# A score stream with six buffers of probabilities, indirect transfers set apart, and side operations at other steps

### Which function is being tuned?

```python
x = layernorm(x + causal_attention(x))   # rotary positions, q @ k.T / sqrt(8), softmax, @ v, @ wo
h = layernorm(x) * ln1_w + ln1_b
x1 = x + full_attention(h)               # no mask
g = layernorm(x1) * ln2_w + ln2_b        # mixture of 8 experts, the best one for each row
e = argmax(g @ gate_w + gate_b)
out = layernorm(x + x1 + gelu(g @ w1[e]) @ w2[e])   # hidden width 512
```

### Which lines change?

`probs` holds three steps (six pairs) in place of two. TensorE's order is now made pair by pair: after two score pairs come the values of all pairs that are three or more behind. Where a side operation is due, it stands after the first score pair of its step, and two score pairs follow it before the next values. Steps for side operations are moved: the turns and downs of the expert rounds have lists of their own, and the fourth down goes from step 51 to 50. The four indirect transfers of rows out are parted by the copies of weights, and the fourth waits for a given exponential; those of the rows back wait for one exponential each, for the first two blocks. The last block sends its rows as before. GpSimd's cuts are written out instead of looped. VectorE takes the sums half a step later in its order.

```diff
+KEPT = 3
...
-UP_AT = (26, 32, 38, 44, 50, 56)
+UP_AT = (26, 32, 38, 44, 49, 55)
+TURN_AT = (30, 36, 42, 48, 53, 59)
+DOWN_AT = (33, 39, 45, 50, 56, 62)
...
-    (13, 14, 16, 18, 20, 22, (25, 26, 29, 30)),
+    (15, 16, 18, 20, 22, 23, (25, 26, 29, 30)),
...
-IN_SHADE = side_order(UP_AT, 5, 7)
-AT_END = side_order(tuple(30 + 6 * r for r in range(ROUNDS)), 8, 13)
+IN_SHADE = side_order(UP_AT, TURN_AT, DOWN_AT)
+AT_END = side_order(*(range(first, first + 6 * ROUNDS, 6) for first in (30, 38, 43)))
...
-        Pr = sb("probs", [P, 2, HG, BLK])
+        Pr = sb("probs", [P, KEPT, HG, BLK])
...
-            def scores(step):
+            def scores(step, p):
 
                 r, t = step["r"], step["t"]
-                for p in range(2):
-                    if 2 * t + p:
-                        pe.wait_ge(exp, 2 * t + p)
-                    for hh in range(2):
-                        rows = slice((2 * p + hh) * ROWS, (2 * p + hh + 1) * ROWS)
-                        last = mm(score_banks(t, p)[:, hh, step["lo"]:BLK],
-                                  KAv[rows, r["g"], step["kt"] * P:(step["kt"] + 1) * P],
-                                  QAv[rows, r["qb"] % 2, r["g"], step["lo"]:BLK])
-                    last.then_inc(S_set, 1)
+                if 2 * t + p:
+                    pe.wait_ge(exp, 2 * t + p)
+                for hh in range(2):
+                    rows = slice((2 * p + hh) * ROWS, (2 * p + hh + 1) * ROWS)
+                    last = mm(score_banks(t, p)[:, hh, step["lo"]:BLK],
+                              KAv[rows, r["g"], step["kt"] * P:(step["kt"] + 1) * P],
+                              QAv[rows, r["qb"] % 2, r["g"], step["lo"]:BLK])
+                last.then_inc(S_set, 1)
...
-                        src = Pr[:, t % 2, h, :].rearrange("k (j o q) -> k j o q", o=2, q=P)[:, first:, odd, :]
+                        src = Pr[:, t % KEPT, h, :].rearrange("k (j o q) -> k j o q", o=2, q=P)[:, first:, odd, :]
...
+            late = []
+
+            def late_values(newest):
+
+
+                closed = False
+                while late and 2 * late[0][0]["t"] + late[0][1] <= newest - 3:
+                    step, p = late[0]
+                    if closed and step["start"] and p == 0 and newest <= 2 * step["t"] + 3:
+                        break
+                    values(step, p)
+                    closed = step["stop"] and p == 1
+                    late.pop(0)
+
+            def run(r, side, freed, old, since):
+
                 keys_there(r)
-                for n, step in enumerate(mine):
-                    pos = r["at"] + n
-                    scores(step)
-                    if n == 0 and old:
-                        values(old[-2], 1)
-                        values(old[-1], 0)
-                    elif n == 1 and old:
-                        values(old[-1], 1)
-                    elif n == 2:
-                        values(mine[0], 0)
-                    if n >= 2:
-                        values(mine[n - 2], 1)
-                        values(mine[n - 1], 0)
-                    if n == TURN_STEP and old and old[-1]["r"]["closes"]:
-                        turn(old[-1]["r"], next((c[1:] for c in reversed(freed) if c[0] < pos), None))
-                    if n == TURN_STEP and r["last"]:
-                        general(r["a"], r["qb"], step["t"] + 1)
-                    for f in side.get(pos, ()):
-                        f()
-                return mine
+                for n in range(r["k1"] - r["k0"]):
+                    step, pos = run_step(r, n), r["at"] + n
+                    turning = n == TURN_STEP and old is not None and old["closes"]
+                    due = turning or pos in side
+                    for p in range(2):
+                        scores(step, p)
+                        late.append((step, p))
+                        since += 1
+                        if since == 1 and due:
+                            if turning:
+                                turn(old, next((c[1:] for c in reversed(freed) if c[0] < pos), None))
+                            for f in side.get(pos, ()):
+                                f()
+                            since, due = 0, False
+                        if n == TURN_STEP and r["last"] and p == 1:
+                            late_values(2 * step["t"] + p)
+                            general(r["a"], r["qb"], step["t"] + 1)
+                            since = 0
+                        if since == 2:
+                            late_values(2 * step["t"] + p)
+                            since = 0
+                return since
...
-                freed = [(7, post_x, n)]
+                freed = [(6, post_x, n)]
...
-                todo = {5: [lambda: post_turn(n - 1)], 7: [lambda: post_project(n - 1)]}
+                todo = {5: [lambda: post_turn(n - 1)], 6: [lambda: post_project(n - 1)]}
...
-            mine = None
+            old, since = None, 0
             for a in (1, 2):
                 for qb in range(NB):
                     pe.wait_ge(q_rows[qb % 2], RDMA * (2 * (a - 1) + qb // 2 + 1))
                     side, freed = side_of(a, qb), freed_in(a, qb)
                     for r in runs_in(a, qb):
-                        mine = run(r, side, freed, mine)
-            values(mine[-2], 1)
-            values(mine[-1], 0)
-            values(mine[-1], 1)
+                        since = run(r, side, freed, old, since)
+                        old = r
+            late_values(2 * (old["t0"] + S // P) + 2)
...
-                    act.wait_ge(pv, 2 * t + p + 5)
+                    act.wait_ge(pv, 2 * (t + LEAD - KEPT) + p + 1)
                     act.wait_ge(S_set, 2 * t + p + 1)
-                    nc.scalar.activation(Pr[:, t % 2, 2 * p:2 * p + 2, lo:BLK], score_banks(t, p)[:, :, lo:BLK],
+                    nc.scalar.activation(Pr[:, t % KEPT, 2 * p:2 * p + 2, lo:BLK], score_banks(t, p)[:, :, lo:BLK],
                                          ACT.Exp, bias=-SHIFT[r["a"]], scale=SCALE).then_inc(exp, 1)
...
-            def cut(t, i):
-
+            def cut(step):
+
+                i = step["lo"] // P
                 for p in range(2):
-                    pool.wait_ge(exp, t * 2 + (p + 3))
-                    pool.sem_inc(cut_seen, 1)
-                    at = Pr[:, i % 2, 2 * p:2 * p + 2, i * P:(i + 1) * P]
+                    pool.wait_ge(exp, 2 * step["t"] + p + 3)
+                    at = Pr[:, step["t"] % KEPT, 2 * p:2 * p + 2, i * P:(i + 1) * P]
                     nc.gpsimd.affine_select(out=at, in_=at, compare_op=ALU.is_ge, fill=0.0, base=0,
                                             pattern=[[0, 2], [1, P]], channel_multiplier=-1).then_inc(cut_done, 1)
 
-            def group(qb, g):
-                for i in range(TB):
-                    cut(g * steps_of(True, qb) + (first_step(1, qb) + qb * TB + i), i)
-
-            def rows_sent(b):
+            def row_out(b, i):
+
+                nc.gpsimd.indirect_dma_start(out=z_sorted, out_offset=bass.IndirectOffsetOnAxis(ap=dest[:, i:i + 1], axis=0),
+                                             in_=zb[:, i, :], in_offset=None).then_inc(m_sent, 16)
+
+            def pace(step):
+
+                pool.wait_ge(exp, 2 * step)
+
+            def experts(b):
 
                 pool.wait_ge(m_dest, b + 1)
                 if b == 0:
                     pool.wait_ge(z_clear, 16 * ROUNDS // 2)
-                for i in range(TB):
-                    nc.gpsimd.indirect_dma_start(out=z_sorted, out_offset=bass.IndirectOffsetOnAxis(ap=dest[:, i:i + 1], axis=0),
-                                                 in_=zb[:, i, :], in_offset=None).then_inc(m_sent, 16)
-
-            def rows_back(b):
-
+                row_out(b, 0)
+                if b == NB - 1:
+                    for i in range(1, TB):
+                        row_out(b, i)
...
+                        if r == 0:
+                            row_out(b, 1)
...
+                    if r == 0 and b < NB - 1:
+                        row_out(b, 2)
+                        pace(first_step(2, b + 1) + 19)
+                        row_out(b, 3)
...
+                    if b < NB - 2:
+                        pace(first_step(2, b + 2) + 1 + i)
...
-                with pool.Fori(0, G) as g:
-                    group(qb, g)
+                for r in runs_in(1, qb):
+                    for i in range(TB):
+                        cut(run_step(r, qb * TB + i))
             for b in range(NB):
-                rows_sent(b)
-                rows_back(b)
+                experts(b)
...
-                    events.append((end + 1, lambda r=r: evac(r)))
+                    events.append((end + 1.5, lambda r=r: evac(r)))
...
-                    due(17)
```

More of the change, by code:

```diff
@@ L114, in first_step, with side_order @@
     return runs_in(a, qb)[0]["t0"] if qb < NB else RUNS[-1]["t0"] + S // P if a == 2 else first_step(2, 0)
[L117 to L121, removed]
+def side_order(up, turn, down):
```

(33 more changed lines are left out.)

### Where does the old version spend its time?

One profiled execution on the slowest core, in us unless ns is written; L12 is line 12 of the kernel. 1 busy time (PEld: TensorE's weight loads), 2 busy tenths in 40 slices (PEclk: granted clock), 3 DMA queues, 4 the chain that ended last, 5 costly groups with the idle time before them and its releaser, 6 DMA issues.

```text
span 972.1 us, 24138 instructions
## 1 busy us (share of the span) xinstructions
PE 847.6 (87%) x9731; PEld 372.8 (38%) x9744; DVE 319.0 (33%) x945; ACT 785.1 (81%) x913; POOL 221.9 (23%) x359
## 2 busy tenths in 40 slices
PE   5689898999999999999989999889999899993361
PEld 2334434344443444333434434434444334442131
DVE  3712614311421034210323322533331543324542
ACT  2468788899999999999989989879989789980630
POOL 4741211111111100000031342033431222331352
PEclk9788999999999999999999999989999989997575
DMA  8974210201110434600100002010000000000101
GB/s 265 280 211 140 88 45 2 88 1 46 45 45 1 101 75 133 173 1 2 45 29 2 2 2 67 7 39 2 2 7 25 12 28 3 2 13 17 38 1 38
DMA packets 34355, 51.58 MB, mean 53 GB/s; under 512 B 4032, under 2 KB 14656, under 8 KB 34240
## 3 DMA queue, kind: packets, MB, share of 16 engines
q1 hardware_dynamic: 32704, 46.30, 16.7%
q0 software_dynamic: 1536, 3.67, 1.3%
HBM read 29.12 MB, written 20.84 MB: 51 GB/s over the span
## 4 chain that ended last, share of the span: by engine, by line
PE 74%; DVE 8%; ACT 8%; issue 4%; DMA 2%; POOL 1%; another core or an unknown queue 1%; POOLq 0%; SPq 0%; ACTq 0%; DVEq 0%
PE ps L475 69%; ACT probs L855 6%; PE ps L480 3%; PE ps L730 2%; ACT squares_blockdiag L892 1%; DVE ln_stats L1056 1%; DVE ln_newton L1049 1%; DMA y_sorted<-early_late 1%; DMA z_rows<-y_sorted,slot_numbers 1%; POOL z_rows L1006 1%; DVE ln_newton L1051 0%; DVE ln_newton L1050 0%; DVE z_rows L1065 0%; DVE squares_blockdiag L1330 0%
## 5 line engine op out<-in xcount | busy, mean ns | idle before, releaser
L855 ACT ACTIVATE probs<-ps 128x1024 f32<-128x1024 f32 (+3 forms) x832 | 741.6, 1007 | 90.8 <-PE ps L475 81.6
L475 PE MATMUL ps<-probs,values 128*9 128x256 f32 (+1 forms) x6528 | 440.3, 383 | 2.1 <-DVE q_rotated L1188 1.6
L475 PE MATMUL ps<-query_rows,key_rows 32*128 32x512 f32 (+3 forms) x1664 | 305.0, 493 | 34.5 <-ACT probs L855 28.7
L475 PEld LDWEIGHTS ps<-probs,values 128*9 128x9 f32 x6528 | 144.7, 91 | 192.9 <-issue 93.4
L475 PEld LDWEIGHTS ps<-query_rows,key_rows 32*128 32x128 f32 x1664 | 127.3, 185 | 236.0 <-ACT probs L855 122.5
L965 POOL TENSOR_SCALAR_AFFINE_SELECT probs<-probs 128x256 f32<-128x256 f32 x128 | 53.8, 421 | 246.8 <-ACT probs L855 243.0
L999 POOL COPY parts<-early_late 128x512 f32 x63 | 37.5, 633 | 144.1 <-PE ps L475 144.1
L1188 DVE COPY q_rotated<-ps 128x512 f32<-128x512 f32 x30 | 20.7, 691 | 143.9 <-PE ps L475 127.3
L978 POOL DMA_INDIRECT z_sorted<-z_rows,slot_numbers x16 | 15.7, 980 | 222.8 <-DVE slot_numbers L1318 219.2
L994 POOL COPY parts<-parts 128x512 f32 x72 | 47.9, 707 | 57.3 <-PE ps L475 52.1
L1200 DVE RECIPROCAL recip<-ps 128x16 f32<-128x16 f32 x32 | 8.2, 257 | 105.4 <-PE ps L480 99.4
(11 more groups left out here) (169 smaller groups left out, 559.5 us busy)
## 6 DMA issues: line engine op xcount, KB each, us to landing
k_scratch<-parts SPq DMA_DIRECT2D x16, 512.0 KB, 3.8
q_scratch<-parts SPq DMA_DIRECT2D x16, 512.0 KB, 5.4
query_rows<-q_scratch SPq DMA_DIRECT2D x32, 256.0 KB, 5.2
key_rows<-k_scratch SPq DMA_DIRECT2D x20, 256.0 KB, 4.9
key_rows<-k_scratch SPq DMA_DIRECT2D x16, 192.0 KB, 4.5
parts<-in_w SPq DMA_DIRECT2D x1, 2048.0 KB, 8.7
early_late<-in_w SPq DMA_DIRECT2D x8, 256.0 KB, 7.3
early_late<-z_sorted SPq DMA_DIRECT2D x4, 384.0 KB, 3.1
```

Source lines behind the costliest of these rows:

```text
L475: return nc.tensor.matmul(out, l, r, start=start, stop=stop, skip_group_check=True)
L855: nc.scalar.activation(Pr[:, t % 2, 2 * p:2 * p + 2, lo:BLK], score_banks(t, p)[:, :, lo:BLK], ACT.Exp, bias=-SHIFT[r["a"]], scale=SCALE). ...
```

### What were the times without the change?

| | |
|---|---|
| time, median of 3 runs | 967.99 us (966.6 to 969.7) |
| the profiled execution's own time | 973.88 us |
| its span | 972.1 us |
| TensorE matmul busy | 847.6 us (87%) |
| ScalarE busy | 785.1 us (81%) |
| VectorE busy | 319.0 us (33%) |
| GpSimd busy | 221.9 us (23%) |
| mean granted TensorE clock | 0.931 of full speed |

### What was expected?

The prediction took ScalarE to bound the score stream, its exponentials alone busy 741.6 us. From 968 us it took 8 for transfers and 19 for buffers and side operations, giving 941; it predicted 942 us, range 926 to 961.

### Did it help?

Slower: a run takes 1.0% more time than it did.

| | before | after |
|---|---|---|
| time, median of 10 runs | 969.32 us (966.6 to 972.22) | 980.73 us (973.58 to 998.65) |
| span of the profiled execution | 972.1 us | 976.8 us |
| TensorE's wait for the taking of the sums | 1.6 us | 24.9 us |
| ScalarE's wait for TensorE, before exponentials | 81.6 us | 99.1 us |

The kernel became slower: the ratio is 1.0102, with a 95% interval of 1.0071 to 1.0133.

What follows compares the result with a forecast made beforehand.

Steps and rivals of the forecast that it cites:

- 8 for the transfers: Score stream: setting the indirect row transfers apart removes two freezes of about 4 us each, 8 us in all.
- 19 for the buffers and the side operations: Score stream: six buffers keep ScalarE fed past side operations; a quarter of 76 us of its waits, 19 us, returns.
- The way to the slower side: Score stream: paced third and fourth transfers land after sorted rows are due, value bursts delay scores; 974 us, slower 0.08.
- two freezes: ScalarE's longest two "remote" waits, 5.0 us together, behind four transfers in a row; about 4 us each with slow values after.
- TensorE has slack for a quarter of ScalarE's waits: Score stream: TensorE needs somewhat less than ScalarE's 1.85 us a step; this small slack returns no more than 19 us.
- The tail: Serial part after the score stream, claimed to stay as it was; no gain counted.

### Why was the prediction wrong?

**The main cause: VectorE takes the sums too late.** The change moves VectorE's taking of a group's sums from one step to one and a half steps past the group's end, and drops the line that had it done between the routing and the layer norm of finished rows. The sums now wait behind what VectorE's program puts ahead of them. In the last two blocks that is a layer norm, and the copy starts only where it ends. TensorE needs that one PSUM bank for the next group: its wait for the sums grew from 1.6 to 24.9 us, with two waits of 4.7 us or more. With VectorE's old order alone put back into the changed kernel, the wait was 3.7 us and the time 954.33 us in place of 977.84. With the new order alone put into the kernel before, the time rose by 23.5 us, from 970.34 to 993.79, and the wait was 17.7 us. The half step and the dropped line were not tried apart. By the code either alone puts the sums behind the layer norm of the last two blocks, since at the dropped line nothing is due yet with the half step; in the causal attention, where the line does not stand, only the half step can act. There TensorE's waits for the sums come to 8.1 of the 24.9 us, two of them 3.62 and 2.68 us long, behind VectorE's splitting of projected rows.

**The step of the prediction that failed.** The prediction was 942 us; its sum, 968 less 8 for the transfers and less 19 for the buffers and the side operations, gives 941. It had no term for VectorE at all and gave no reason for that, though the diff moves VectorE's taking of the sums. VectorE is busy for only a third of the span, but TensorE waits for what it does, and that wait, put at nothing, grew by 23.3 us. The way to the slower side that it named (paced transfers landing late, bursts of three values) was not what happened either: both are still there in the kernel of 954.33 us. That this kernel lies in the predicted range of 926 to 961 us does not bear out the sum: it got there by other sizes than those of the two terms, as the paragraphs on the transfers and the buffers show.

**A wait can cost more than its length.** Behind the wait of 4.76 us TensorE ran at half its clock. The granted clock around it, in the changed kernel, by stretches (us, busy us and number of instructions of TensorE, its weight loads, VectorE, ScalarE and GpSimd, then the granted clock of TensorE, DMA share, GB/s):

```profile
640.00:643.00 3.00, 2.00 (x22) 0.71 (x20) 2.76 (x8) 3.00 (x4) 2.83 (x5) 1.00 0.00 0
643.00:649.80 6.80, 3.04 (x28) 1.01 (x32) 3.61 (x5) 1.52 (x3) 4.66 (x7) 0.50 0.08 29
649.80:656.00 6.20, 6.20 (x82) 2.66 (x78) 0.62 (x3) 6.20 (x8) 0.00 (x0) 1.00 0.39 108
```

In the middle stretch the clock is 0.50 of full speed, the lower of its two levels (1.2 of 2.4 GHz). TensorE had been at the upper one until it stopped, and 16 values took 1.89 us right after the wait where 1.05 us is usual. Not every wait had that behind it: 24 values took 2.75 us after the wait of 3.62 us in the causal attention, but the usual 1.48 us after the one of 2.68 us. The same place with the old order of VectorE, where TensorE does not stop:

```profile
632.00:639.00 7.00, 6.94 (x78) 2.99 (x78) 5.53 (x19) 6.96 (x9) 4.34 (x7) 1.00 0.09 30
```

So 21.2 us less of waiting for the sums (24.9 less 3.7) go with 23.5 us less of time, and in the kernel before 16.1 us more of it (17.7 less 1.6) with 23.5 us more.

**The transfers: the mechanism was right, the size too small.** Four indirect transfers in a row were said to freeze the stream twice, for 4 us each and 8 us in all. With VectorE's old order put back, the transfers set apart gave 954.33 us and in rows again 967.89: 13.6 us, in which the pacing of the transfers back has a share that was not told apart. The freezes came back with the rows, 2.46 us of ScalarE's idle time in one of them, followed by values at 1.90 us for 16. The prediction counted two freezes, the two that the profile puts down to "remote" for ScalarE; there are three, and the first stands in the profile as a wait of 2.02 us for TensorE. Shared among three the 13.6 us are 4.5 us each, near the 4 us assumed.

**The buffers and the order of TensorE: 19 us were said, none can be told.** With VectorE's order as before and the transfers in rows again, so with the six buffers, TensorE's order and the moved side operations alone, the kernel took 967.89 us against 970.34 for the kernel before, ratio 0.9956 to 1.001. The six buffers are no idle part of it: with the transfers apart and VectorE's old order, four of them gave 996.71 us where six gave 954.33. As far as these runs tell, they pay for the new order and no more; the transfers apart were not tried in the kernel before, with its order of TensorE. That TensorE has slack for a quarter of ScalarE's waits was argued from a step's length alone, and the runs do not bear it out.

**The tail** was said to stay. In the traces it shrank a little: TensorE's longest wait for VectorE's layer norm of `z_rows` is 9.9 us before and 6.4 us after, perhaps because the last expert round of the block before now comes one step earlier. No run isolates this.

### What carries over to other kernels?

Before moving an operation by half a step on an engine that is mostly idle, look at what then stands ahead of it in that engine's order, and at who waits for its result: a PSUM bank with a single place makes the engine that empties it part of the critical chain, whatever its busy share. When a change of many parts comes out slower, list the waits of the limiting engine by releaser before and after: a new name with the size of the loss (here 1.6 to 24.9 us) is the first thing to undo, and undoing it alone can turn a loss of 1% into a gain of 1.6%. Issue several indirect transfers apart from each other, with other work of the issuing engine between them.

### What did the runs show of the hardware?

Four indirect transfers in a row held up engines that have no part in them. In the kernel with the rows put back, ScalarE (idle 2.46 us) and VectorE (5.71 us, where it waits 3.76 us at this place with the transfers apart) went on at 640.22 and 640.45, about a microsecond after the fourth transfer, though the last scores and values recorded before had ended 1.4 and 2.1 us earlier. TensorE, which waits for ScalarE's next exponential, went on after 2.50 us. The same was seen in three blocks. With copies of weights between the first three transfers no such stop was seen, and in the third block ScalarE ran on through all four, though the fourth followed the third 1.29 us later, as close as in a row. How the transfers hold the others was not settled.

VectorE's layer norm ran slower beside GpSimd's copies. In the changed kernel a 128x4 operation with two inputs took 0.52 us while GpSimd copied weights, against 0.16 us otherwise. The last four operations of the layer norm, the scaling, took 3.35 us with copies beside them, against 1.13 us without them in the run with VectorE's old order. First lines of the changed kernel, then of that run:

```profile
639.10 0.17 DVE L1071 TENSOR_SCALAR ln_newton<-ln_newton 128x4 int32<-128x4 int32 x1
...
639.51 0.16 DVE L1074 TENSOR_TENSOR ln_newton<-ln_newton 128x4 f32<-128x4 f32 x1
...
639.94 2.28 POOL L1011 COPY parts<-parts 128x512 f32 x4 [1.80 <-issue]
...
641.71 0.52 DVE L1074 TENSOR_TENSOR ln_newton<-ln_newton 128x4 f32<-128x4 f32 x1
```

```profile
632.13 1.72 POOL L1018 COPY parts<-early_late 128x512 f32 x3
632.16 1.72 DVE L1071 TENSOR_SCALAR ln_newton<-ln_newton 128x4 int32<-128x4 int32 x1
...
636.28 1.13 DVE L1090 TENSOR_SCALAR x_rows<-x_rows,ln_meanvar,ln_newton 128x128 f32<-128x128 f32 x4
```

In the run with VectorE's old order the copy out of PSUM ran beside GpSimd's copies and took its usual 0.69 us, but a 128x4 operation with one input took 1.72 us there (0.17 us in the changed kernel, with no copy beside it). So the layer norm ahead of the sums is longer by what the copies beside it cost; that they are the cause is read from the times alone, as no run took them away. The Trainium skill, page "GPSIMD Engine Reference", section "Key points", says that GpSimd shares its SBUF interfaces with VectorE, and contends with VectorE's instructions that have two inputs in SBUF or run in a mode with two ports. By that statement the trace agrees for the operations with two inputs, 0.52 against 0.16 us; for the four scaling operations and the one of 1.72 us it shows the slowing, and not which mode they ran in.
